# Narrow attentions: half as many query and key projections, and their layout by way of memory off the chip

**Trace summary.** The page is one execution under the profiler, slowest core; times in us unless marked ns, Lnnn a source line. Parts: engine busy times, 40 slices in busy tenths (PEclk is TensorE's granted clock), DMA queues, the critical chain, the costliest instruction groups (busy, mean ns, idle before and its releaser), DMA issues.

```text
span 1324.6 us, 25935 instructions
## 1 busy us (share of the span) xinstructions
PE 1064.2 (80%) x8996; PEld 831.3 (63%) x8996; DVE 927.6 (70%) x2235; ACT 702.8 (53%) x1499; POOL 268.7 (20%) x365
## 2 busy tenths in 40 slices
PE   1899999999995799998699600767999996775998
PEld 1788888888874677776444200656777764664886
DVE  4678778778765577877544969355788775886665
ACT  2576576658655255555546963233555554342443
POOL 1000000000000344444001947002333332320000
PEclk9899999999999799999899955787999997996999
DMA  8000000000003000000000000010000001000000
GB/s 317 1 1 1 0 0 0 0 0 0 0 1 113 0 2 2 2 2 2 1 0 0 0 0 0 0 64 1 2 2 2 2 2 64 1 0 0 17 16 32
DMA packets 6226, 21.59 MB, mean 16 GB/s; under 512 B 1408, under 2 KB 3712, under 8 KB 5120
## 3 DMA queue, kind: packets, MB, share of 16 engines
q1 hardware_dynamic: 6144, 20.48, 4.1%
HBM read 18.38 MB, written 2.10 MB: 15 GB/s over the span
## 4 chain that ended last, share of the span: by engine, by line
PE 58%; DVE 21%; ACT 8%; issue 6%; DVEq 2%; POOL 1%; DMA 1%; SPq 0%; POOLq 0%; ACTq 0%
PE bank L483 22%; PE duo L483 7%; PE duo L562 4%; PE duo L672 4%; PE duo L787 3%; PE duo L799 3%; DVE peaks L1356 3%; PE bank L608 2%; DVE rowmax L1280 2%; PE bank L696 2%; ACT hi L1007 2%; PE bank L492 2%; PE bank L787 1%; PE bank L587 1%; DVE q L1365 1%
## 5 line engine op out<-in xcount | busy, mean ns | idle before, releaser
L1356 DVE TENSOR_REDUCE peaks<-duo 128x4 f32<-128x1024 f32 x128 | 155.8, 1217 | 35.6 <-PE duo L672 35.5
L1000 ACT ACTIVATE pT<-duo 128x1024 f32<-128x1024 f32 x128 | 131.1, 1024 | 86.7 <-PE duo L678 81.4
L977 ACT ACTIVATE p<-duo,rowmax 128x128 f32<-128x128 f32 (+1 forms) x256 | 106.0, 424 | 113.5 <-DVE rowmax L1280 113.0
L1755 POOL TENSOR_SCALAR q_shift<-hi,top_rows 128x256 fp32r<-128x256 f32 x64 | 58.8, 919 | 264.1 <-ACT hi L1007 264.1
L799 PE MATMUL duo<-downT_w,up 128*128 128x256 f32 x192 | 43.8, 392 | 84.4 <-DVE up L1348 84.4
L1280 DVE TENSOR_REDUCE rowmax<-duo 128x1 f32<-128x128 f32 (+1 forms) x256 | 78.8, 349 | 45.1 <-PE duo L562 44.7
L672 PE MATMUL duo<-hi,q 32*128 32x256 f32 x512 | 82.2, 334 | 25.1 <-DVE peaks L1356 15.9
L799 PEld LDWEIGHTS duo<-downT_w,up 128*128 128x128 f32 x192 | 37.9, 198 | 90.8 <-DVE up L1348 85.3
L492 PE MATMUL bank<-ident,wide_xn 128*128 128x128 f32 x160 | 31.0, 334 | 74.6 <-DVE wk_lo L1233 27.3
L1007 ACT ACTIVATE hi<-bank 128x512 fp32r<-128x512 f32 x64 | 38.3, 598 | 83.6 <-PE bank L483 83.6
L678 PE MATMUL duo<-q,hi 32*128 32x256 f32 x512 | 80.2, 331 | 1.6 <-DVE q_shift L1374 1.4
(11 more groups left out here) (286 smaller groups left out, 3327.5 us busy)
## 6 DMA issues: line engine op xcount, KB each, us to landing
x<-in_x SPq DMA_DIRECT2D x1, 2048.0 KB, 8.2
ctxT<-in_ctxT SPq DMA_DIRECT2D x1, 2048.0 KB, 8.3
expertT_w<-in_expertT SPq DMA_DIRECT2D x1, 2048.0 KB, 7.7
c_tok<-in_c_tok SPq DMA_DIRECT2D x1, 2048.0 KB, 7.8
out<-y SPq DMA_DIRECT2D x4, 512.0 KB, 2.9
wq<-in_wq SPq DMA_DIRECT2D x1, 1024.0 KB, 10.2
wk<-in_wk SPq DMA_DIRECT2D x1, 1024.0 KB, 12.2
wv<-in_wv SPq DMA_DIRECT2D x1, 1024.0 KB, 14.5
```

Of the source, the lines that this page charges most:

```text
L977: last = act.activation(a.p[:, h % a.p_ring, col:col + nk], bank[SCORES_IN[h]][:, col:col + nk], ACT.Exp, bias=rowmax[:, h, qt:qt + 1], ac ...
L1000: act.activation(a.pT[:, g % 4, :], duo[1][:], ACT.Exp).then_inc(s.exp, 1)
L1356: dve.tensor_reduce(a.peaks[:, g // 2 % 2, g % 2 * 2:g % 2 * 2 + 2, :].rearrange("p i q -> p (i q)"), duo[0][:].rearrange("p (q k) -> p q ...
```

**Old kernel.**

| | before |
|---|---|
| median of 3 runs | 1329.92 us (1327.59 to 1331.71) |
| the profiled execution: its own time, its span | 1326.34 us, 1324.6 us |
| first narrow attention | from 424.0 to 645.4 us of the span |
| its first and last scores | 440.8 and 628.2 us |

**Computes.**

```python
def _L1_attn_ref(x, w_attn, w_out):        # H = 16, D = 16
    q, k, v = jnp.split(jnp.einsum('btc,fc->btf', x, w_attn), 3, axis=-1)
    ...                                    # split into heads
    attn = jax.nn.softmax(jnp.einsum('bhqd,bhkd->bhqk', q, k) * D ** -0.5, axis=-1)
    y = jnp.einsum('bhqk,bhkd->bhqd', attn, v)
    ...
    return jnp.einsum('btc,fc->btf', y, w_out)

x = x + _L0_xattn_ref(_layernorm(x), ctx, ctx, Wq, Wk, Wv, Wo, bo)   # the same with keys, values of ctx
...
x = x + _L1_attn_ref(_layernorm(x), w_attn, w_out)
```

**Modification.** The weights of queries and keys are no longer doubled: 256 columns, two projection jobs a batch (`t0`, `t1`), each for eight heads. The split parts of a job (`parts`: k low, k high, q high, q low) are written by three DMAs to an image in memory off the chip, in strips of 32 rows that hold the ones and zeros from the start of the kernel on; one DMA of 1 MB reads the strips of eight heads back (`heads`). The maxima are turned as rows (4 of 512 per part) and two small DMAs put them into the strips of `heads`. GpSimd's row work goes. The turned scores trail by seven slots, and the jobs of a batch begin a batch earlier.

```diff
-NARROW_JOBS = {0: (("nm3", -1), ("oT1", -1), ("t1", 0)), 1: (("v0", 0),), 2: (("nm0", 0), ("oT2", -1), ("t2", 0)), 3: (("v1", 0),),
-               4: (("nm1", 0), ("oT3", -1), ("t3", 0)), 5: (("xT", 1), ("mixT", -1)), 6: (("nm2", 0), ("oT0", 0), ("t0", 1)),
-               7: (("o", -1),)}
+NARROW_JOBS = {0: (("nm1", -1), ("oT3", -2), ("t0", 1)), 1: (("mixT", -2),), 2: (("oT0", -1), ("o", -2)), 3: (),
+               4: (("nm0", 0), ("oT1", -1), ("t1", 1)), 5: (), 6: (("oT2", -1), ("v0", 1), ("v1", 1)), 7: (("xT", 2),)}
-LAG = 3
+LAG = 7
...
+    images = [nc.dram_tensor(f"images{t}", (2, P, 4, S), F32).ap() for t in range(2)]
...
-        w.q = sb(f"wq{n}", [P, DC, H * PAD], F32, where)
+        w.q = sb(f"wq{n}", [P, DC, D], F32, where)
...
-        a.hi = sb(f"hi{n}", [P, tiles, 2, S], F32R, where)
-        a.q, a.q_shift, a.k_ones = (sb(f"{m}{n}", [P, tiles, S], F32R, where) for m in ("q", "q_shift", "k_ones"))
+        a.parts = [sb(f"parts{n}_{u}", [P, 4, S], F32R, where) for u in range(2)]
+        a.heads = [[sb(f"heads{n}_{u}{t}", [P, 2, 4, S], F32R, where) for t in range(2)] for u in range(2)]
+        a.peak_rows = [[sb(f"peak_{part}{n}_{u}", [H // 4, 2 * S], F32R, where) for part in ("hi", "lo")] for u in range(2)]
...
 # TensorE, before the scores
-                        wait_kept(f"t{slot // 2}", b)
-                        pe.wait_ge(s.k_ones, new // 2 + 1)
+                        pe.wait_ge(s.spread[new // 4 % 2], 16 * (b + 1))
...
-                        wait_kept(f"nm{old % PAIRS // 2}", old // PAIRS)
+                        pe.wait_ge(s.shifted[old // 4 % 2], 32 * (old // PAIRS + 1))
...
 # ScalarE and VectorE, evacuation of a projection job
-                    act.activation(a.hi[:, int(name[1])].rearrange("p a n -> p (a n)"), frm[:], ACT.Copy).then_inc(s.hi, 1)
+                    act.activation(a.parts[t][:, 1:3].rearrange("p a n -> p (a n)"), frm[:], ACT.Copy).then_inc(s.hi, 1)
...
-                    dve.scalar_tensor_tensor(out=a.q[:, t, :], in0=a.hi[:, t, 0, :], scalar=lo_rows[:], in1=frm[:, 0:S],
-                                             op0=ALU.mult, op1=ALU.add)
-                    dve.tensor_tensor(a.k_ones[:, t, :], frm[:, S:2 * S], a.hi[:, t, 1, :], ALU.subtract).then_inc(kept, 1)
+                    dve.tensor_tensor(a.parts[t][:, 3], frm[:, 0:S], a.parts[t][:, 1], ALU.subtract)
+                    dve.tensor_tensor(a.parts[t][:, 0], frm[:, S:2 * S], a.parts[t][:, 2], ALU.subtract).then_inc(kept, 1)
...
 # GpSimd
-                pool.tensor_scalar(a.q_shift[:, t, :], a.hi[:, t, 0, :], top_rows[:], None, ALU.mult)
...
-                pool.tensor_scalar(a.k_ones[:, t, :], a.k_ones[:, t, :], top_rows[:], one_rows[:], ALU.mult, ALU.add).then_inc(s.k_ones, 1)
...
 # SyncE
+        def spread(s, a):
+            def heads(b, t):
+                ...
+                sp.wait_ge(s.kept[k], n + 1)
+                if b:
+                    sp.wait_ge(s.spread[t], 16 * b)
+                rows = images[t].rearrange("a (j h r) i n -> h (a j) r (i n)", h=2, r=HD1)
+                made = a.parts[t][:].rearrange("p i n -> p (i n)").bitcast(F32)
+                for to, frm in ((rows[0][:, :, S:4 * S], made[:, S:4 * S]), (rows[0][:, :, 0:S], made[:, 2 * S:3 * S]),
+                                (rows[1][:, :, 0:2 * S], made[:, 0:2 * S])):
+                    sp.dma_start(to, frm).then_inc(s.written[t], 16)
+                sp.wait_ge(s.written[t], 16 * 3 * (b + 1))
+                if b >= 2:
+                    sp.wait_ge(s.turned, (b - 2) * PAIRS + 4 * t + 4)
+                sp.dma_start(a.heads[u][t][:].rearrange("p a i n -> p a (i n)").bitcast(F32),
+                             images[t].rearrange("a p i n -> p a (i n)")).then_inc(s.spread[t], 16)
+
+            def shifts(b, t):
+                ...
+                for part in range(2):
+                    sp.dma_start(a.heads[b % 2][t][HD1 + part:P:PAD, :, 2, :].bitcast(F32),
+                                 a.peak_rows[t][part][:].rearrange("j (a n) -> j a n", a=2).bitcast(F32)).then_inc(s.shifted[t], 16)
```

More of the change, by code:

```diff
@@ L148, in tile @@
     return (g if m >= 0 else g - 1, m % FT) if there else None
-NARROW_JOBS = {0: (("nm3", -1), ("oT1", -1), ("t1", 0)), 1: (("v0", 0),), 2: (("nm0", 0), ("oT2", -1), ("t2", 0)), 3: (("v1", 0),),
-               4: (("nm1", 0), ("oT3", -1), ("t3", 0)), 5: (("xT", 1), ("mixT", -1)), 6: (("nm2", 0), ("oT0", 0), ("t0", 1)),
-               7: (("o", -1),)}
+NARROW_JOBS = {0: (("nm1", -1), ("oT3", -2), ("t0", 1)), 1: (("mixT", -2),), 2: (("oT0", -1), ("o", -2)), 3: (),
+               4: (("nm0", 0), ("oT1", -1), ("t1", 1)), 5: (), 6: (("oT2", -1), ("v0", 1), ("v1", 1)), 7: (("xT", 2),)}
 PAIRS = H // 2
-LAG = 3
+LAG = 7
 def narrow_jobs(b, slot):
     return [(name, b + d) for name, d in NARROW_JOBS[slot] if 0 <= b + d < B]
-NARROW_NUMBER = {job: n for n, job in enumerate(job for b in range(-1, B + 1) for slot in range(PAIRS) for job in narrow_jobs(b, slot))}
+NARROW_NUMBER = {job: n for n, job in enumerate(job for b in range(-2, B + 2) for slot in range(PAIRS) for job in narrow_jobs(b, slot))}
 def nth_job(name, b):
@@ L179, in four_at @@
 def four_at(b, slot):
-    g = b * PAIRS + slot - 5
-    return g // 2 if slot % 2 and 0 <= g < B * PAIRS else None
+    g = b * PAIRS + slot - LAG - 2
+    return g // 2 if g % 2 == 0 and 0 <= g < B * PAIRS else None
 def groups(eng, body):
@@ L228, in build_in @@
     with ExitStack() as here:
-        narrow = {f"{n}_{part}": sb(f"nw{n}_{part}", [P, DC, H * PAD], F32R, here) for n in "qk" for part in ("hi", "lo")}
+        narrow = {f"{n}_{part}": sb(f"nw{n}_{part}", [P, DC, D], F32R, here) for n in "qk" for part in ("hi", "lo")}
+        cross_src = [[sb(f"src_{part}{u}", [P, DC, S], F32R, here) for part in ("hi", "lo")] for u in range(2)]
     wideT = sb("wideT", [P, DC, B * S])
@@ L290, in narrow_buffers @@
         a = Attention()
-        tiles = H * PAD // P
-        a.hi = sb(f"hi{n}", [P, tiles, 2, S], F32R, where)
-        a.q, a.q_shift, a.k_ones = (sb(f"{m}{n}", [P, tiles, S], F32R, where) for m in ("q", "q_shift", "k_ones"))
-        a.v = [sb(f"v{n}_{u}", [P, TT, H, PAD], F32, where) for u in range(2)]
+        a.parts = [sb(f"parts{n}_{u}", [P, 4, S], F32R, where) for u in range(2)]
+        a.heads = [[sb(f"heads{n}_{u}{t}", [P, 2, 4, S], F32R, where) for t in range(2)] for u in range(2)]
+        a.v = [sb(f"v{n}_{u}", [P, TT, H, PAD], F32, where) for u in range(3)]
         a.wv_parts, a.wo_parts = ([sb(f"nw{m}_{part}{n}", [P, DC, D], F32R, where) for part in ("hi", "lo")] for m in "vo")
-        a.peaks = sb(f"peaks{n}", [P, 2, 4, TT], F32, where)
-        a.peaks_apart = [sb(f"peaks_apart{n}_{u}", [P, TT, P], F32, where) for u in range(2)]
+        a.peaks = sb(f"peaks{n}", [P, 2, TT, H // 2], F32, where)
+        a.peak_rows = [[sb(f"peak_{part}{n}_{u}", [H // 4, 2 * S], F32R, where) for part in ("hi", "lo")] for u in range(2)]
         a.pT = sb(f"pT{n}", [P, 4, 4 * S], F32, where)
@@ L345, in build_in @@
         a1 = narrow_buffers(0, here)
-        a1.src_parts = [[sb(f"src_{part}{u}", [P, DC, S], F32R, here) for part in ("hi", "lo")] for u in range(2)]
+        a1.src_parts = cross_src
     first.close()
@@ L402, in attention_sems @@
         s.made, s.kept = ([sem(f"{what}{k}_{n}") for k in range(2)] for what in ("job_made", "job_kept"))
-        s.xn, s.src, s.bias, s.hi, s.masked = (sem(f"{m}_{n}") for m in ("xn", "src", "bias", "hi", "masked"))
+        s.xn, s.bias, s.hi = (sem(f"{m}_{n}") for m in ("xn", "bias", "hi"))
         s.scores, s.rowmax, s.exp, s.inv, s.norm = (sem(f"{m}_{n}") for m in ("scores", "rowmax", "exp", "inv", "norm"))
         s.xn_hi = sem(f"xn_hi_{n}")
-        s.mix_hi, s.w_hi, s.w_lo = sem(f"mix_hi_{n}"), sem(f"w_hi_{n}"), sem(f"w_lo_{n}")
-        s.src_hi = sem(f"src_hi_{n}")
+        s.mix_hi = sem(f"mix_hi_{n}")
         s.turned_p, s.pT, s.pv, s.mix = (sem(f"{m}_{n}") for m in ("turned_p", "pT", "pv", "mix_kept"))
@@ L413, in narrow_sems @@
         s.made, s.kept = ([sem(f"n_{what}{k}_{n}") for k in range(3)] for what in ("made", "kept"))
-        s.xn, s.xn_hi, s.mix_hi, s.src_hi, s.src, s.bias = (sem(f"n_{m}_{n}") for m in ("xn", "xn_hi", "mix_hi", "src_hi", "src", "bias"))
-        s.w_hi, s.w_lo, s.hi, s.k_ones = (sem(f"n_{m}_{n}") for m in ("w_hi", "w_lo", "hi", "k_ones"))
-        s.scores, s.rowmax, s.peak_hi, s.peaks = (sem(f"n_{m}_{n}") for m in ("scores", "rowmax", "peak_hi", "peaks"))
+        s.xn, s.xn_hi, s.mix_hi = (sem(f"n_{m}_{n}") for m in ("xn", "xn_hi", "mix_hi"))
+        if n == 1:
+            s.src_hi, s.src, s.bias = (sem(f"n_{m}_{n}") for m in ("src_hi", "src", "bias"))
+        s.w_hi, s.w_lo, s.hi = (sem(f"n_{m}_{n}") for m in ("w_hi", "w_lo", "hi"))
+        s.scores, s.rowmax, s.peak_hi = (sem(f"n_{m}_{n}") for m in ("scores", "rowmax", "peak_hi"))
```

(94 more changed lines are left out.)

71 lines of the change are left out of this document (29 added, 42 removed).

**Forecast.** It took the two narrow attentions to be bound by TensorE, the busiest engine, and the chain scores, row maxima, next scores. 6 + 7.5 - 18 = -4.5 us in each, -9 in all, gave 1321 us, range 1300 to 1343.

**Outcome.** The edit hardly moved the run time (+0.33%).

The changed kernel takes 1334.19 us (median of 16 runs, 1329.0 to 1395.57), against 1330.26 us of the kernel before beside it: a ratio of 1.0033, 95% interval 1.0018 to 1.0049. It is slower by a third of a per cent, 3.9 us. The run of 1395.57 us, at a mean granted clock of 0.79 where the others have 0.90 to 0.92, is left out of the ratio. The profiled execution took 1332.04 us, its span is 1330.3 us, 5.7 us over the span before.

A forecast was written before the change was run, and what follows sets the result against it.

The forecast's parts named there:

- Saved work and steady state: In each narrow attention, two of four q/k projection jobs a batch go: 2.2 us saved a batch, 18 us over eight.
- Drain: At the end of each narrow attention, turned scores trail by seven steps instead of three: four more of 1.9 us, +7.5.
- Fill: Before each attention's first scores, split parts go off the chip and back: 9 us, less 1.3 and about 2, +6.
- Transfers hidden in later batches: In each attention's later batches, the transfers off the chip and back have five steps or more and hide.
- The strongest way to the other side: Attention steps stay bound by maxima and subtractions, 2.85 us; 8 us back, fill and drain cost 15: 1344 us.

**Why the prediction missed.**

It forecast 1321 us, 9 us faster; the kernel came out 3.9 us slower, inside the range but on the other side. The main cause is the fill: in each attention the scores can't begin before the split queries and keys of the first batch have been written off the chip and read back. That takes 13.9 us, of which the three writes are 8.2, with their bytes moving at only 120 GB/s. With the writes of the first batch alone left out, the kernel took 1317.5 us, 0.9909 of the time before (0.9886 to 0.9932).

- **Saved work and steady state: the size was right, the reason in part.** Forecast were 2.2 us a batch and 18 us an attention, less than the 3.0 us of TensorE's work because the maxima wait for copy and subtractions. Eight slots fell from 23.9 to 21.7 us, and the 64 maxima span 17.3 us less in the first attention and 18.1 in the second. TensorE does wait for maxima that stand behind the subtractions, 0.35 and 0.94 us in eight slots, and the step after a projection lasts 2.7 us, not 3. The longest wait, 1.12 us, is for maxima behind VectorE's sum of the output projection and the layer norm's statistics, which the prediction did not name. That the middle of its range of 1.5 to 3 us was met so closely is partly luck.
- **Drain: right.** Forecast were four further steps of 1.9 us, 7.5 us. Measured: 8.3 and 6.7 us. In the first attention the last turned scores come 14.0 us after the last maxima instead of 6.4. It is the price of the same transfers: with the turned scores five slots behind instead of seven, TensorE waited 2.7 us in a half batch for the maxima on their way through the queue, and the kernel took 1445 us.
- **Fill: the step that failed.** Forecast were +6 us, of it 9 us for the way off the chip and back (1 MB read near 4.5, three writes 2.5, the rest issue and waits), less 3.3 us that GpSimd's row work and the halved weight splitting give back. Measured: +11.6 and +11.0. The way took 13.9 us, the give-back was 2.8, and the first scores after the wait ran at half clock, 1.23 us instead of 0.74. In the way, the read, at 5.7 us, was 1.2 over. The writes took 8.2 us with their issue, where 2.5 and a share of 2 had been allowed: this is the term that was mis-sized. The step was sized from a load of 2 MB alone, though the page before has a write to memory off the chip, the output's, 512 KB in 2.9 us. At that write's 288 GB/s the 768 KB of a half batch would move in 2.7 us, an estimate and close to the 2.5 of the prediction. What it did not ask is whether this layout lets a write move so fast. It moved for 6.5 us at 120 GB/s: the DMA engines' busy share was 0.48 between 441 and 447 us, when the writes moved, and 1.02 between 450 and 452 us, in the read:

```profile
441.00:447.00 6.00, 2.17 (x16) 1.76 (x14) 2.10 (x5) 1.85 (x4) 3.26 (x3) 0.97 0.48 126
450.00:452.00 2.00, 0.00 (x0) 0.00 (x0) 0.00 (x0) 0.00 (x0) 0.00 (x0) 0.50 1.02 365
```

  The Trainium skill, in "DMA: Bandwidth & Descriptors", section "Why a DMA increments its semaphore by 16 and not by 1", says that such a DMA is shared by as many engines, at most 16, as divide the slowest dimension of both its patterns. Here that dimension of the image is 8 (four strips of two tiles), and the busy share of 0.48 agrees with it; another order of the dimensions was not tried, so the width is the likely reason for the low rate and not a shown one. The same page, in "Anatomy of one DMA — SWDGE (gpsimd) path", puts most of the fixed cost of about 2 us of a DMA issued from GpSimd in the receipt of the last write, heaviest for memory off the chip. These DMAs are issued from SyncE, and their trace shows no such receipt by itself: with one write of 384 KB left of the three, it took 1.3 us until the engines started, 3.8 us while the bytes moved at 104 GB/s, and 0.35 us from there to the next issue.
- **Transfers hidden in later batches: right.** With only two batches of eight sent through memory the steady state was the same, 21.7 us for eight slots, and the time was 1331.7 us, a ratio of 1.0030 where the change has 1.0033. The traffic cost nothing that these runs show; the transfers of the first batch do.
- **The strongest way to the other side was the wrong one.** It was a steady state that gives back only 1 us a batch; it gave back 2.2. The slower outcome came by the fill: 2 x 5.3 us more than forecast turn -9 into +1.6 us.
- **What is left.** The two attentions together are 2.1 us longer by the traces (+2.6 and -0.5). The stages around them add 3.6 us of the 5.7 by which the spans differ, and most of it goes with stretches of half clock. The first attention starts 1.7 us later. Just before it the granted clock was 0.50 from 414.0 to 420.8 us, where it was 1.00 in the kernel before, as these rows of the kernel before and of the changed one show:

```profile
414.00:420.80 6.80, 5.18 (x44) 4.92 (x45) 1.81 (x16) 1.76 (x2) 0.00 (x0) 1.00 0.41 149
414.00:420.80 6.80, 5.62 (x30) 5.13 (x27) 1.14 (x11) 1.76 (x2) 0.00 (x0) 0.50 0.14 41
```

  Of the eight traces, the two without half clock there start the attention at 424.0 and 423.5 us, the six with it at 424.5 to 426.3. The feed-forward between the attentions took 237.7 us before and 239.3 after. It took 237.7 to 238.3 us in the four traces in which the clock is 1.00 in its first 5 us, and 239.0 to 239.6 in the four in which it is 0.65 to 0.69. The length of the drain before it does not decide this: 25.0 us in a trace of the first kind, 24.8 in the changed kernel. What does was not tried. Keeping TensorE at full clock through the fill gained at most 2 us.

**What to carry to other kernels.**

A layout by way of memory off the chip cost nothing here where it ran slots ahead, and its full time once for every start of the pipeline: count pipeline starts (here two), multiply by writes and read, and add the slots that the longer lead leaves half empty at the end. Price a write by a write of the same profile, and then ask whether the new one can move as fast: here the output's, with the DMA engines 0.84 busy, moved at 288 GB/s, and the strips, with the engines 0.45 busy, at 120. And when an experiment puts one DMA ahead of another on a queue that works in order, see what now stands behind it: here the read put first made the fill 8.6 us shorter and the slots 8 us longer, and only the kernel that left the first batch's writes out showed what they cost.

**What the runs showed of the hardware.**

Three writes of 384, 128 and 256 KB to memory off the chip took 8.2 us with their issue, and the read of 1 MB that waited for them 5.7 us. One write of 384 KB took 5.5 us, 3.8 of it with bytes moving at 104 GB/s and the DMA engines 0.43 busy. The output's write of 512 KB took 2.9 us, with its bytes moving at 288 GB/s and the engines 0.84 busy. A load of 2 MB lands in 7.7 us. SyncE's issue of the three writes lasted 1.9 to 4.0 us, where that of the 1 MB read took 0.36 to 0.38 us. Traffic of 173 GB/s through the DMA engines left the times of TensorE's, VectorE's and ScalarE's work beside it unchanged (17.47, 16.54 and 12.33 us busy of 20, against 17.47, 16.45 and 12.23 without it). The granted clock of one kernel was at its full or its half level in different stretches of otherwise equal stages: a drain of 24 to 25 us became one of 29.0 with 13.7 us of half clock in it.
